# Attention values on half-row tiles, a moved shared unit, and a last block in idle banks

**Trace summary.** How to read it: one execution, slowest core, us unless ns; L and a number is a source line. 1 busy time by engine, 2 the same in 40 slices (tenths; PEclk the granted TensorE clock), 3 DMA queues, 4 the chain that set the end, 5 groups by cost and what they waited for, 6 DMA issues and landing times.

```text
span 267.9 us, 6121 instructions
## 1 busy us (share of the span) xinstructions
PE 250.7 (94%) x2096; PEld 204.8 (76%) x2097; DVE 196.4 (73%) x494; ACT 147.3 (55%) x288; POOL 115.4 (43%) x208
## 2 busy tenths in 40 slices
PE   7789999999999999999999997899999999999993
PEld 2576879797878698766667775788888888889882
DVE  3797988989898878664568983857986475656566
ACT  3267787878887786647567787457221313132320
POOL 6412414144444443621459993950015636354530
PEclk9999999999999999999999999999999999999999
DMA  5998000000000000000000000000000010010101
GB/s 153 302 293 313 2 2 1 2 1 2 0 2 0 2 0 2 0 0 2 2 2 2 2 1 2 1 0 2 0 5 0 0 42 0 0 39 0 39 0 39
DMA packets 8088, 8.46 MB, mean 32 GB/s; under 512 B 1280, under 2 KB 6784, under 8 KB 7936
## 3 DMA queue, kind: packets, MB, share of 16 engines
q1 hardware_dynamic: 8064, 8.14, 9.5%
HBM read 7.09 MB, written 1.05 MB: 30 GB/s over the span
## 4 chain that ended last, share of the span: by engine, by line
PE 76%; DVE 8%; ACT 7%; issue 4%; POOL 4%; DVEq 0%; POOLq 0%; ACTq 0%
PE ps L1479 19%; PE ps L1486 12%; PE ps L1243 8%; PE ps L1280 5%; PE ps L1267 5%; PE ps L1375 4%; PE ps L1201 3%; PE ps L1260 3%; PE ps L1273 2%; ACT s_work L531 2%; PE ps L1354 2%; PE ps L1223 2%; PE ps L1209 1%; PE ps L1341 1%; ACT decay L602 1%
## 5 line engine op out<-in xcount | busy, mean ns | idle before, releaser
L682 ACT ACTIVATE g_sub<-ps 128x512 f32<-128x512 f32 x40 | 23.9, 596 | 56.3 <-PE ps L1479 55.5
L426 POOL TENSOR_TENSOR g_exp<-g_exp 128x512 f32<-128x512 f32 x24 | 30.9, 1288 | 47.9 <-DVE g_exp L1046 46.9
L493 ACT ACTIVATE xn<-x_res,nb,rs 128x128 f32<-128x128 f32 (+1 forms) x48 | 20.5, 485 | 13.7 <-POOL nb L320 13.5
L963 DVE TENSOR_TENSOR g_sub<-ps,g_sub 128x512 f32<-128x512 f32 x20 | 13.8, 688 | 12.5 <-ACT g_sub L682 12.5
L326 POOL TENSOR_TENSOR xn_lo<-xnT,xn_hi 128x256 fp32r<-128x256 f32 x8 | 6.3, 793 | 34.2 <-ACT xnT L487 34.2
L1486 PEld LDWEIGHTS ps<-we_d_s,g_sub 128*128 128x128 f32 x160 | 19.5, 192 | 1.9 <-DVE g_sub L963 1.1
L1486 PE MATMUL ps<-we_d_s,g_sub 128*128 128x128 f32 x160 | 20.0, 276 | 0.9 <-DVE g_sub L963 0.9
L766 DVE TENSOR_TENSOR g_sub<-ps,g_max 128x1024 f32<-128x1024 f32 x16 | 19.6, 1225 | 0.5
L537 ACT COPY eT<-ps 128x1024 f32<-128x1024 f32 x16 | 15.5, 1015 | 7.6 <-PE ps L1267 7.6
L602 ACT ACTIVATE decay<-ps,giT 128x384 f32<-128x384 f32 x32 | 16.8, 580 | 4.7 <-PE ps L1344 4.5
L765 DVE TENSOR_REDUCE g_max<-ps 128x16 f32<-128x1024 f32 x16 | 19.3, 1207 | 0.0
(11 more groups left out here) (238 smaller groups left out, 670.4 us busy)
## 6 DMA issues: line engine op xcount, KB each, us to landing
ctxT_s<-in_ctxT SPq DMA_DIRECT2D x1, 1024.0 KB, 5.0
x_res<-in_x SPq DMA_DIRECT2D x1, 768.0 KB, 7.4
out<-x_res SPq DMA_DIRECT2D x3, 256.0 KB, 2.3
we_g_s<-in_we_g SPq DMA_DIRECT2D x1, 640.0 KB, 5.5
we_u_s<-in_we_u SPq DMA_DIRECT2D x1, 640.0 KB, 6.6
we_d_s<-in_we_d SPq DMA_DIRECT2D x1, 640.0 KB, 8.6
wg<-in_wgT SPq DMA_DIRECT2D x1, 512.0 KB, 3.8
qblk_s<-in_qblk SPq DMA_DIRECT2D x1, 512.0 KB, 5.3
```

The lines of the kernel that those rows point to most:

```text
L426: pool.tensor_tensor(acc[:], acc[:] if e > 1 else yw[0][:], yw[e % 2][:], ALU.add).then_inc(acc_p, 1)
L493: ins = act.activation(xn[:, n, :], x[:, t * TT + n, :], ACT.Identity, bias=nb[:, n:n + 1], scale=rs[:, n:n + 1])
L682: act.activation(si[par][:], halves(ps0, par), ACT.Silu).then_inc(si_a, 1)
```

**Old kernel.**

| what | value |
|---|---|
| time, median of three runs | 271.71 us (269.86 to 271.84) |
| profiled execution, its own time | 270.04 us |
| profiled execution, span | 267.9 us |
| PE busy | 250.7 us (94%) |
| DVE busy | 196.4 us (73%) |
| ACT busy | 147.3 us (55%) |
| POOL busy | 115.4 us (43%) |
| granted TensorE clock, mean | 0.998 |

**Task.**

```python
x = x + attn(layernorm(x)); x = x + mlstm(layernorm(x), ctx); x = x + ffn(layernorm(x))

# attn, H = 16 heads of D = 8, L = 64 latents, chunks of 128 tokens
gates  = softmax((x @ W_g.T).reshape(B, T, H, L) * scale, axis=-1)
scores = einsum('zhld,bhncd->bhnlc', q, kc) * scale      # causal: token c <= latent l
probs  = softmax(where(causal, scores, -inf), axis=-1)
attn   = einsum('bhnlc,bhncd->bhld', probs, vc)
out    = einsum('bhld,bthl->bthd', attn, gates).reshape(B, T, C) @ W_p.T

# ffn, 8 routed experts (top 2 of 8 by weight comb) and 2 shared units
eo = einsum('nei,ehi->neh', silu(g) * u, we_down)
y  = einsum('neh,ne->nh', eo, comb) + (silu(x @ ws_gate.T) * (x @ ws_up.T)) @ ws_down.T
```

**Change tried.** Four things. (1) The attention values are computed transposed: 16 matmuls of `vaug` (64 rows by 32 columns) against the transposed probabilities (64 rows by 128 columns), into ps1; ACT copies them to `avT`, and four PE transposes put them into ps4, the projection's bank, once the residual add has read the projection there. The next scores wait for the copy to `avT`. (2) The order within an attention step is changed on all engines: the transposes of the second half of the gates move into the next step, behind its scores; DVE adds the residual ahead of the values' normalisation, and its steps are written out instead of looped. (3) In the last step of the mLSTM stage the second shared unit is issued ahead of the transposes of batch 4. (4) In the last block the down-projections of experts 6 and 7 go to ps3 and ps4 without a wait; ACT weighs expert 5 and POOL adds it; DVE adds experts 4, 6 and 7 and then the sum, in two halves.

```diff
-        vaug = sb("vaug", [P, VCOLS])
+        vaug, avT = sb("vaug", [P, HP, 32]), sb("avT", [P, TT, 256])
...
+        ylast = eT[:].rearrange("p g t -> p (g t)")[:, 0:BLK * P].rearrange("p (n c) -> p n c", n=BLK)
...
+        value_cols = lambda n: ps1[:, 512 * n:512 * n + 256]
...
             def attn_step(t, front=True, nxt=True, tail=True):
                 if front:
                     low_part(t + 1)
+                    turn_keys(t + 1)
                 if nxt:
                     scale_bias(var1_v, t + 2, mv1, ve1[:], rs1[:], nb1[:], xn1_a, rs1_p)
                 if front:
-                    turn_keys(t + 1)
                     latents(t)
                 if tail:
...
+            pool.wait_ge(ylast_a, 1)
+            pool.wait_ge(acc_p, (NB - 1) * (E - 1) + E // 2 - 1)
+            pool.tensor_tensor(acc[:], acc[:], ylast, ALU.add).then_inc(acc_p, 1)
...
             def copy_pT(t, tail):
                 act.wait_ge(pt_mm, t + 1)
                 if tail:
+                    act.wait_ge(av_mm, t)
+                act.copy(pT[:], ps1[:]).then_inc(pT_a, 1)
+
+            def copy_avT(t, tail):
+                act.wait_ge(av_mm, t + 1)
+                if tail:
                     act.wait_ge(at_mm, t)
-                act.copy(pT[:], ps1[:]).then_inc(pT_a, 1)
+                act.copy(avT[:], ps1[:].rearrange("p (n c) -> p n c", n=TT)[:, :, 0:256]).then_inc(avT_a, 1)
 
...
             def step(t, tail=True, q=True, rows=False):
                 copy_v(t, tail)
+                if tail:
+                    copy_eT(t - 1, 0, ps0, q)
+                normalise(t + 1, rs1, nb1, xn1, rs1_p, xn1_a)
+                if tail:
+                    copy_eT(t - 1, 1, ps2, q)
                 if q:
                     normalise(t - 2, rs2, nb2, xn2, rs2_p, xn2_a)
-                normalise(t + 1, rs1, nb1, xn1, rs1_p, xn1_a)
+                exp_scores(t, tail)
                 if tail:
                     copy_wu(t)
                 if q:
                     copy_qT(t - 2)
-                exp_scores(t, tail)
+                if tail:
+                    exp_gates(t, 0, False)
                 act.wait_ge(g_mm, 2 * t + 2)
                 if rows:
                     act.wait_ge(gr_mm, 1)
                 copy_pT(t, tail)
                 if tail:
                     copy_wnT(t)
-                exp_gates(t, 0, not tail)
+                else:
+                    exp_gates(t, 0, True)
+                copy_avT(t, tail)
                 exp_gates(t, 1, not tail)
-                copy_eT(t, 0, ps0, tail)
-                copy_eT(t, 1, ps2, tail)
...
+            k, e = NB - 1, E // 2 + 1
+            act.wait_ge(dn_mm, routed(k, e) + 1)
+            act.wait_ge(comb_v, 1)
+            for n in range(BLK):
+                ins = act.activation(ylast[:, n, :], halves(ps2, e)[:, n * P:(n + 1) * P], ACT.Identity,
+                                     scale=comb[:, e, k * BLK + n:k * BLK + n + 1])
+            ins.then_inc(ylast_a, 1)
...
-            def step(t, nxt=2, tail=True):
+            def step(t, nxt=2, tail=True, q=True):
 
                 first = not tail
-                if nxt == 2 and not first:
-                    stats(t + 2, bn1)
                 subtract_max(ps1, 16, s_max[:], s_sub[:], s_mm, t + 1, None if first else p_a, t, ssub_v)
-                if nxt == 2 and not first:
-                    moments(bn1, mv1, var1_v)
                 subtract_max(ps0, H, g_max[:, 0, :], g_sub[:, 0, :], g_mm, 2 * t + 1, None if first else ge_a, 2 * t - 1, gsub_v)
                 if first:
                     dve.wait_ge(x_ld, 16)
+                if nxt == 2:
                     stats(t + 2, bn1)
                 if tail:
                     weights(t)
                 subtract_max(ps2, H, g_max[:, 1, :], g_sub[:, 1, :], g_mm, 2 * t + 2,
                              None if first else ge_a, 2 * t, gsub_v)
-                if first:
-                    dve.wait_ge(rs1_p, 2)
-                    moments(bn1, mv1, var1_v)
                 if nxt:
                     keys(t + 1)
+                if tail:
+                    attn_residual(t)
+                if nxt == 2:
+                    dve.wait_ge(rs1_p, t + 2)
+                    moments(bn1, mv1, var1_v)
+                if tail:
+                    stats(t - 1, bn2)
                 dve.wait_ge(at_mm, t + 1)
-                av = ps1[:].rearrange("q (p w) -> q p w", p=HP)
-                den = av[:, :, 0:TT * WV].rearrange("q p (n j) -> q p n j", n=TT)[:, :, :, 2 * D]
-                own.step(dve.reciprocal(a_rden[:], den))
+                av = ps4[:].rearrange("q (n p j) -> q n p j", n=TT, p=HP)
+                own.step(dve.reciprocal(a_rden[:], av[:, :, :, 2 * D]))
                 if tail:
                     dve.wait_ge(lat_p, t)
-                if nxt == 2:
-                    dve.wait_ge(rs1_p, t + 3)
 
                 def normalise_half(h2):
                     r = slice(64 * h2, 64 * h2 + 64)
-                    chunks = av[r, :, 0:TT * WV].rearrange("q p (n j) -> q p n j", n=TT)
-                    return tt(a_n[r], chunks[:, :, :, D * h2:D * h2 + D], a_rden[r].unsqueeze(3).to_broadcast([64, HP, TT, D]), ALU.mult)
+                    return tt(a_n[r], av[r, :, :, D * h2:D * h2 + D], a_rden[r].unsqueeze(3).to_broadcast([64, TT, HP, D]), ALU.mult)
 
                 normalise_half(0).then_inc(ah_v, 1)
-                if tail:
-                    attn_residual(t)
                 normalise_half(1).then_inc(at_v, 1)
                 if tail:
-                    stats(t - 1, bn2)
-                own.wait()
+                    if q:
+                        dve.wait_ge(rs2_p, t - 1)
+                    moments(bn2, mv2, var2_v)
                 dve.wait_ge(at_v, t + 1)
                 if tail:
                     dve.wait_ge(wt_mm, t)
-                tt(lat[64:128, :, D:2 * D], a_n[64:128, :, 0, :], a_n[64:128, :, 1, :], ALU.add).then_inc(lat_v, 1)
-                if tail:
-                    moments(bn2, mv2, var2_v)
+                tt(lat[64:128, :, D:2 * D], a_n[64:128, 0, :, :], a_n[64:128, 1, :, :], ALU.add).then_inc(lat_v, 1)
...
-            def add_weighted(k, e):
+            def add_weighted(k, e, ps):
                 dve.wait_ge(dn_mm, routed(k, e) + 1)
-                own.wait()
                 for n in range(BLK):
                     xn_ = x[:, k * BLK + n, :]
-                    ins = dve.scalar_tensor_tensor(out=xn_, in0=halves(ps2, e)[:, n * P:(n + 1) * P],
-                                                   scalar=comb[:, e, k * BLK + n:k * BLK + n + 1], in1=xn_, op0=ALU.mult, op1=ALU.add)
-                    if e == E - 1 and n % 2 and n < BLK - 1:
-                        ins.then_inc(fin_v, 1)
-                    elif n < BLK - 1:
-                        own.count(ins)
-                ins.then_inc(fin_v if e == E - 1 else yw_v, 1)
-                if e < E - 1:
-                    dve.wait_ge(yw_v, k * E + e + 1)
+                    own.count(dve.scalar_tensor_tensor(out=xn_, in0=ps[:, n * P:(n + 1) * P],
+                                                       scalar=comb[:, e, k * BLK + n:k * BLK + n + 1], in1=xn_, op0=ALU.mult, op1=ALU.add))
+                own.wait()
...
-            xb = x[:, k * BLK:(k + 1) * BLK, :]
-            dve.wait_ge(acc_p, k * (E - 1) + E // 2 - 1)
-            own.step(tt(xb, xb, acc, ALU.add))
-            for e in range(E // 2, E):
-                add_weighted(k, e)
+            add_weighted(k, E // 2, halves(ps2, E // 2))
+            add_weighted(k, E - 2, ps3)
+            add_weighted(k, E - 1, ps4)
+            dve.wait_ge(acc_p, k * (E - 1) + E // 2)
+            for i in range(2):
+                part = slice(k * BLK + i * BLK // 2, k * BLK + (i + 1) * BLK // 2)
+                tt(x[:, part, :], x[:, part, :], acc[:, i * BLK // 2:(i + 1) * BLK // 2, :], ALU.add).then_inc(fin_v, 1)
...
+            def transpose_gates(t, n, ps):
+                pe.wait_ge(ge_a, 2 * t + n + 1)
+                for p in range(HP):
+                    ins = pe.transpose(ps[:, p * P:(p + 1) * P], g_exp[:, n, p * P:(p + 1) * P], ident[:])
+                ins.then_inc(et_mm, 1)
+
             def step(t, nxt=True, tail=True, q=True):
                 first = not tail
 
                         pe.wait_ge(zero_p, 1)
                         pe.wait_ge(q_ld, 16)
                     else:
-                        pe.wait_ge(at_v, t)
+                        pe.wait_ge(avT_a, t)
                     sides = [(ps1[:, 512 * i:512 * i + 512], slice(64 * i, 64 * i + 64)) for i in range(2)]
                     for bank, rows in sides:
                         mm(bank, rep_b[rows, :], latent_mask_b[rows, :], start=True, stop=True)
                                      skip_group_check=True)
                     ins.then_inc(s_mm, 1)
 
-                def transpose_gates(n, ps):
-                    pe.wait_ge(ge_a, 2 * t + n + 1)
-                    for p in range(HP):
```

(110 more changed lines are left out.)

7 lines of the change are left out of this document (3 added, 4 removed).

**Outcome.** Run time went down by 1.3%.

| what | before | after |
|---|---|---|
| median of the runs compared | 271.03 us (4 runs, 269.86 to 271.84) | 267.21 us (4 runs, 266.85 to 267.79) |
| profiled execution, its own time | 270.04 us | 267.79 us |
| profiled execution, span | 267.9 us | 266.0 us |
| PE busy | 250.7 us (94%) | 246.9 us (93%) |
| DVE busy | 196.4 us (73%) | 195.8 us (74%) |

The ratio is 0.9869, 95% interval 0.9833 to 0.9906: 3.5 us faster by the ratio; the two medians differ by 3.8 us.

What follows compares the result with a forecast made beforehand. TensorE was taken to bound the attention steps, busy 12.23 of 12.44 us, with VectorE and ScalarE close behind. From 271.7 us, attention 1.6, border 0.7 and last block 1.0 came off, giving 268.4 us, range 265.0 to 271.6.

Steps and rivals of the forecast that it cites:

- Attention: Attention steps: 0.25 us gained a step, over six and a half steps 1.6 us.
- The work term: Attention values: 32 passes at 37 ns take 1.2 us instead of 1.97; with four transposes, TensorE's step work falls about 0.3 us.
- A gap of about 0.5 us ahead of the values' transposes: Attention step: transposes wait for the residual add (0.42 us) and copy to `avT` (about 0.58); ScalarE's load grows to about 10.3.
- Border: Before batch 4's transposes: a unit of about 1.4 us fills TensorE's 1.81 us wait; half counted, 0.7 us.
- Last block: End of kernel: four of VectorE's 16 weighted adds go, 1.2 us; the later plain add costs some 0.2; 1.0 us left.
- The feared slowdown: Attention: non-overlapping passes at 75 ns plus the gap add 0.9 us a step, ending at 276.3 us; over 1% slower: 0.11.

**Why the prediction was right, and which of its terms were off.**

The forecast was 268.4 us and the measured median 267.21 us. The main cause of the gain is the cheaper form of the attention values. With VectorE's and GpSimd's new order alone, and the old values, a steady attention step took 12.81 us and the kernel 272.43 us; with the new values in the same order of VectorE, and the gates' transposes at their old place, the step took 11.95 us and the kernel 267.56 us. From start to start, the 0.86 us are made up so: the values group 1.80 us before and 0.60 after, four more transposes 0.46, the projection and the gates' transposes 0.19 more together, and 0.31 less waiting ahead of the scores. So 0.55 us are work that TensorE no longer has, and 0.31 us are a wait that VectorE's new order had brought in and that the early copy out of the scores' bank removed. How much the smaller group would give without that copy was not tried.

- **Attention, forecast 1.6 us, measured 2.2 us.** The size came out near, and in part by luck. The prediction had 0.3 us less work for TensorE in a step, a new gap of 0.5 us, and in favour the scores that no longer wait for the normalisation, without a price; it counted 0.25 us. Work and gap alone would make the step longer, and in the kernel before the scores of a steady step did not wait: TensorE's only idle time there, 0.21 us of 12.44, stood ahead of the values group. Measured in the changed kernel, TensorE had 0.68 us less work in a step (12.23 to 11.55) and 0.40 us more idle time (0.21 to 0.61), so that step gained 0.28 us, and the two next to it 0.31. The work saved was forecast about 0.4 us too small, and the lost time was too small by nearly as much. With the attention part alone, six steps from the second on took 73.91 us instead of 75.63, 1.7 us less; the rest of the 2.2 lies in the first and the last step.
- **The work term.** The prediction took 37 ns for each of 32 passes, the pace at which weights of 128 rows by 32 columns had loaded, and so 1.2 us for the group. It took 0.67 us, 21 ns each, and its loads of 64 rows by 32 columns 0.40 us, 12.5 ns each. This is the term that was mis-sized, by 0.5 us a step.
- **A gap of about 0.5 us ahead of the values' transposes.** It came, at 0.61 us: TensorE waits there for VectorE's residual add. The other half of the reasoning, that ScalarE's load would grow to 10.3 us, did not come true: 9.99 us after 9.96.
- **The new order.** The prediction counted it neither as gain nor as loss. It is a loss here. With the old values and the new order the kernel took 287.35 us, since nothing covers VectorE's normalisation any more (TensorE idles 2.06 us before the next scores). With the new values and the gates' transposes left at their old place it took 267.56 us, 0.6 us less than with the change's order on the same chip (268.15), since half of these transposes then covers the residual add and the 0.61 us wait is gone.
- **Border, forecast 0.7 us.** The reason for counting half was right in kind, but whether half was left is not shown. The unit did move into the wait of 1.81 us, but with this alone the next transposes started only 0.37 us earlier and the unit behind them no earlier than before, for both wait on VectorE; a VectorE step that the down-projections behind them wait for ended 0.08 us earlier. Its run gave a ratio of 0.997 with an interval that includes 1, and its one run at full clock was 0.8 to 0.9 us below before's two. At full clock the whole change took 266.99 us (the middle of three) and the attention part alone 268.15 us; less 0.8 to 1.1 us for the last block that leaves 0.1 to 0.4 us, across runs that may be of different chips. Its exact worth stays open.
- **Last block, forecast 1.0 us.** Its stretch shrank by 0.8 us in the trace, and alone it gained about 1 us at full clock (268.90 to 269.32 against 269.89 to 270.50 us), though the medians of all its runs, 270.58 against 270.33 us, show no gain, as more of its runs had the half clock. VectorE's weighted adds fell from 4.72 to 3.41 us, a little more than the 1.2 us counted. Between them VectorE now waits 0.39 us for TensorE, and the work handed to ScalarE and GpSimd ended 0.8 us before it was needed.
- **The feared slowdown**, small passes that don't overlap at 75 ns each, did not come: 21 ns. Its price was also added up too low: 0.4 us for the group, 0.45 for the transposes and 0.5 for the gap are 1.4 us a step, not 0.9.

The attention's 2.2 us and the 1.2 us between the attention part alone and the whole change make 3.4 us, against 3.1 us between the whole kernels at full clock; before itself took 270.4 us at full clock on one chip and 270.1 on another. This is no independent check of the border, whose share was taken from that difference. The median of before, 271.03 us, also holds two runs near 271.8, by their times of the kind with half clock in the middle (their clocks are not on record), and the median of after is from runs of which three of four were at full clock; that is why the medians differ by somewhat more than the parts.

The Trainium skill, in "TensorEngine Tiling (Array Packing)", Key Properties, says that different tiles of the array can load weights and multiply in parallel. The trace agrees: 32 passes on tiles of 64 rows by 32 columns, each with 128 moving columns, took 0.67 us or 21 ns each, where in the same step 16 passes on larger tiles, of 64 rows by 128 columns, with as many moving columns took 1.05 us or 66 ns each.

**What to carry to other kernels.**

- When a group of matmuls is paced by its weight loads (here 1.86 us of loads of 128 columns in a group of 1.97 us, for 34 columns of output each), try swapping the operands so that the narrow one is the weight, and let the small matmuls fall on different tiles. Four transposes to turn the result round cost 0.46 us here, and the group gave back 1.2 from start to start.
- Work on the bottleneck engine that needs nothing new is cover. Before moving it, list which wait it hides: with the 16 transposes moved away and the old values kept, TensorE stood still for 2.06 us a step, and moving them cost 0.2 us a step even with the new values.
- When a step frees a bank earlier, look for the next owner's wait: here TensorE had 0.68 us less work in a step and the step gained 0.30 us, because the projection's bank was now needed before VectorE had read it.

**What the runs showed of the hardware.**

- 32 passes on tiles of 64 rows by 32 columns, each with 128 moving columns, took 0.67 us, 21 ns each, and the next group started 0.59 us after their first, so they started 19 ns apart or less on average. That is well under the 37 ns that each load of a weight of 128 rows by 32 columns had taken in the kernel before. The Trainium skill, in "TensorE: Matmul & The Clock Gate", section "Wait — 56ns, not 53.3ns?", states that start-to-start never drops below about 25 ns. It doesn't say there for which tiles; across the small tiles of this group the trace has less, and the measurement decides.
- The granted clock halved for about 3 us, from 2.4 to 1.2 GHz, in some executions of a kernel and not in others, with TensorE busy both before and during the fall (1.96 us of 2.00 before it and 2.00 of 2.00 in it, in the trace of the kernel with the last block alone). By their mean clock 5 of 16 and 5 of 7 timed runs of the same kernel before had it. The place differs too, near 110 us in two profiled runs and near 169 us in two others. It cost the kernel before 1.5 us a run, nearly half of what was to be measured.
- In the kernel whose step had a TensorE wait of 2.06 us, the mean granted clock of the following steps was 0.80 to 0.90, and the step that took 14.06 us at full clock was followed by steps of 14.92 to 16.90 us. Before that kernel's first fall to half clock, near 50 us, TensorE had stood still for 2.11 and 2.06 us in two steps; the kernels whose steps had waits of 0.21 to 0.61 us showed no fall within the steady steps. That the wait caused the falls fits these rows but was not tested by itself.
